# Attention over shared latents, with first exponentials ahead of the last projection and nine first norms on ScalarE

### What is the reference?

```python
h = _layernorm(x)                                   # 2048 rows of 2048, per sequence
q = rms_norm(h @ wq_a, ...) @ wq_b                  # rank 64, then 16 heads of 64 + 64
ckv = h @ wkv_a                                     # 64 latents + 64 rotary keys
kv = rms_norm(compressed_kv, ...) @ wkv_b           # 16 heads of 64 keys + 64 values
k_nope, value_states = kv[..., :64], kv[..., 64:]
q_pe, k_pe = apply_rope(q_pe), apply_rope(k_pe)     # k_pe is shared by all heads
attn = softmax(query_states @ key_states.T * 128 ** -0.5)
out = (attn @ value_states) @ wo
x = x + _layernorm(out)
x = x + _layernorm(ffn(_layernorm(x)))              # 2048 x 2048, with a gated low-rank part
```

### Which lines change?

The values are no longer computed ahead. The rows of `V` are replaced by `cK`, the normed latents themselves (64 columns and one of ones per key tile), which all heads share; they come from `cT` by a product with the identity. After the transposing DMA, a product with the value weights of two heads (`wv_b`, block-diagonal) turns the weighted latents in `woL` into values, in place, once for each pair of heads and query block. The first four exponentials use one score buffer and are issued before and between the last projection's parts; their scores touch only the first twelve key tiles. ScalarE does nine of the sixteen first norms instead of three, each issued one row tile ahead.

```diff
-ACT_NORM = (6, 10, 14)
+NG0 = 4
+ACT_NORM = (5, 6, 7, 9, 10, 11, 13, 14, 15)
+X_USES = [("R", 0), ("M", 0), ("M", 1), ("R", 1), ("C", 0), ("R", 2), ("C", 1)]
...
-        Vsb = [kmem.take(f"V{rt}", [128, 1040]) for rt in range(RT_F)]
+        cK = kmem.take("cK", [128, RT_F * 65])
+        kmem.take("spare", [128, 14500])
...
+        def buf(e):
+            return 0 if e < NG0 else (e + 1) % NS
...
             pl.wait_ge(t_PB, RT_F // GR)
+            for ph in range(2):
+                pl.dma_start(
+                    out=wv_b[ph * 64:(ph + 1) * 64, :].rearrange("p (a c) -> p a c", c=128)[
+                        :, :, ph * 64:(ph + 1) * 64],
+                    in_=wkvbv_d.rearrange("p (a b c) -> p b a c", b=2, c=64)[:, ph, :, :]).then_inc(d_wv, 16)
             pl.dma_start(out=wo_b[:, :].rearrange("p (t c) -> p t c", c=D),
...
-            def values(rt):
...
+            def latents_back(g, ps):
+                te.wait_ge(v_ct, g + 1)
+                for j in range(GR):
+                    rt = g * GR + j
+                    mm = te.matmul(ps[:, j * 64:(j + 1) * 64], cT[0:64, rt * 128:(rt + 1) * 128],
+                                   ident_b[0:64, 0:64], start=True, stop=True)
+                mm.then_inc(t_X, 1)
...
-            first_query(0)
-            first_query(1)
-            project_a(RT_F // GR - 1)
-            values(RT_F - 2 * GR + 2)
-            project_b(RT_F // GR - 1)
-            values(RT_F - 2 * GR + 3)
+            first_query(0, psP[0][:, 0:512], psP[0][:, 512:1024])
+            latents_back(2, psX[1])
+            first_query(1, psP[1][:, 512:1024], psX[0][:, :])
+            project_a(3)
...
+            def value_pair(pi, ps, queries):
+                c, p = divmod(pi, NH // 2)
+                if pi == 0:
+                    te.wait_ge(d_wv, 32)
+                te.wait_ge(d_ob[pi % NOB], 16 * (pi // NOB + 1))
+                te.wait_ge(v_qx, queries)
...
+                te.matmul(ps, wv_b[:, p * 128:(p + 1) * 128], woL[p][:, c * 512:(c + 1) * 512],
+                          start=True, stop=True).then_inc(t_V, 1)
...
                     for t in range(4):
                         mm = te.matmul(psO[i % 2][:, t * 65:(t + 1) * 65],
                                        eS[e % NE][:, j * 512 + t * 128:j * 512 + (t + 1) * 128],
-                                       Vsb[kt][:, h * 65:(h + 1) * 65], start=(kt == 0 and t == 0),
+                                       cK[:, kt * 65:(kt + 1) * 65], start=(kt == 0 and t == 0),
                                        stop=(kt == RT_F - 1), skip_group_check=True)
...
-                    if kt == 4 and i + 2 < 2 * NH:
+                    if kt == (3 if i >= 1 else 13) and i + 2 < 2 * NH:
                         query_a(i + 2)
-                    if kt == 9 and i + 2 < 2 * NH:
+                    if kt == (7 if i >= 1 else 15) and i + 2 < 2 * NH:
                         query_b(i + 2)
+                    if kt == 11 and i >= 3 and i % 2 == 1:
+                        value_pair((i - 3) // 2, psO[(i + 1) % 2][:, :], min(i + 3, 2 * NH))
...
             scores(0)
-            squares(RT_F // GR - 1)
+            te.wait_ge(v_cK, 1)
+            squares(3, psX[1])
+            project_b(3, range(0, RT_F // 2))
+            scores(1)
+            project_b(3, range(RT_F // 2, RT_F))
+            scores(2)
+            te.wait_ge(x_X, N_X + 1)
+            latents_back(3, psX[1])
...
+            attend(0)
+            scores(3)
+            attend(1)
...
+            te.wait_ge(v_qx, 2)
+            te.wait_ge(v_kp, RT_F // GR)
             te.wait_ge(v_ct, RT_F // GR)
-            values(RT_F - GR)
-            done = 0
-            for e in range(1, NG):
+            for e in range(NG0, NG):
                 scores(e)
...
+                attend(e - LAG)
...
 # ScalarE, in the loop over row tiles
-                if rt in ACT_NORM:
-                    norm(rt)
+                if rt + 1 in ACT_NORM:
+                    norm(rt + 1)
                 slab_out(rt)
...
-                if rt >= 2 * GR:
-                    values_out(rt - 2 * GR)
-            for rt in range(RT_F - 2 * GR, RT_F - GR):
-                values_out(rt)
+                if g >= 1 and rt % GR == 2:
+                    latents_out(g - 1)
...
 # VectorE, between the loop over row tiles and attention, and in attention
-            for i in range(2):
-                query(i, psP[i][:, 0:512], psP[i][:, 512:1024])
-            ve.wait_ge(v_qx, 2)
-            rope_keys(RT_F // GR - 1)
-            latents(RT_F // GR - 1)
+            rope_keys(2)
+            latents(2)
+            ve.wait_ge(v_kp, 3)
+            query(0, psP[0][:, 0:512], psP[0][:, 512:1024])
+            latents_copy(2)
+            query(1, psP[1][:, 512:1024], psX[0][:, :])
+            latents(3)
+            rope_keys(3)
+            latents_copy(3)
...
+                if i >= 3 and i % 2 == 1:
+                    value_out((i - 3) // 2, psO[(i + 1) % 2][:, :])
```

More of the change, by code:

```diff
@@ L42 @@
 NLN = 4
-ACT_NORM = (6, 10, 14)
[L44 to L55, removed]
+ACT_NORM = (5, 6, 7, 9, 10, 11, 13, 14, 15)
+X_USES = [("R", 0), ("M", 0), ("M", 1), ("R", 1), ("C", 0), ("R", 2), ("C", 1)]
 X_AT = {use: k for k, use in enumerate(X_USES)}
+N_X = len(X_USES)
 def _yarn_cos_sin(seq_len=SEQ, dim=64):
@@ L177, in build_full @@
         kmem = Stretch(nc, qmem.at, SB_HI)
-        b0 = kmem.at
+        wv_b = kmem.take("wv_b", [128, NH * 64])
+        b1 = kmem.at
         cT = kmem.take("cT", [128, SEQ])
-        Vsb = [kmem.take(f"V{rt}", [128, 1040]) for rt in range(RT_F)]
+        cK = kmem.take("cK", [128, RT_F * 65])
+        kmem.take("spare", [128, 14500])
         amem = Stretch(nc, kmem.at, SB_HI)
@@ L199, in build_full @@
         one = Stretch(nc, d0, SB_HI)
-        wkvbv_b = one.take("wkvbv_b", [64, NH * 64])
         sq = one.take("sq", [128, 512], F32)
@@ L213, in build_full @@
         slab = [one.take(f"slab{i}", [128, RT_F * 512]) for i in range(2)]
-        two = Stretch(nc, a0, b0)
+        two = Stretch(nc, a0, qmem.at)
         xr = [two.take(f"xr{i}", [128, D], F32) for i in range(2)]
-        three = Stretch(nc, b0, d0)
+        three = Stretch(nc, b1, d0)
         xr += [three.take(f"xr{i}", [128, D], F32) for i in range(2, NX)]
@@ L261, in build_full @@
         d_small, d_rope, d_wq = sem("d_small"), sem("d_rope"), sem("d_wq")
-        d_wqk, d_wkvbv, d_ident = sem("d_wqk"), sem("d_wkvbv"), sem("d_ident")
+        d_wqk, d_wv, d_ident = sem("d_wqk"), sem("d_wv"), sem("d_ident")
         d_rows, d_wqkva = sem("d_rows"), sem("d_wqkva")
@@ L278, in build_full @@
         t_PA, t_PB, t_X, x_X = sem("t_PA"), sem("t_PB"), sem("t_X"), sem("x_X")
-        v_kp, v_ct, v_VL = sem("v_kp"), sem("v_ct"), sem("v_VL")
+        v_kp, v_ct, v_cK = sem("v_kp"), sem("v_ct"), sem("v_cK")
+        t_V, v_V = sem("t_V"), sem("v_V")
         p_row = sem("p_row")
@@ L292, in build_full @@
         as_ = Ev(ST, nc, "a_self")
+        cK3 = cK[:, :].rearrange("p (t c) -> p t c", c=65)
         wq3 = wqbaug_b[0:64, 0:NH * 192].rearrange("p (h c) -> p h c", c=192)
@@ L395, in _pool @@
             pl.dma_start(out=sink_b[:, :], in_=sink_d[:, :]).then_inc(d_rope, 16)
-            pl.dma_start(out=wkvbv_b[:, :], in_=wkvbv_d[:, :]).then_inc(d_wkvbv, 16)
             pl.wait_ge(v_stat, 6)
             pl.dma_start(out=wqbaug_b[0:64, 0:NH * 192], in_=wqbaug_d[:, :]).then_inc(d_wq, 16)
-            for rt in range(RT_F):
-                pl.memset(Vsb[rt][:, :].rearrange("p (h c) -> p h c", c=65)[:, :, 64:65],
-                          1.0).then_inc(p_V1, 1)
+            pl.memset(cK3[:, :, 64:65], 1.0).then_inc(p_V1, 1)
+            pl.memset(wv_b[:, :], 0.0).then_inc(p_V1, 1)
+            pl.wait_ge(p_V1, 2)
             pl.memset(ones_b[:, :], 1.0).then_inc(p_row, 1)
@@ L446, in project_a, with project_b @@
                 mm.then_inc(t_PA, 1)
-            def project_b(g):
-                for t in range(RT_F):
+            def project_b(g, tiles=range(RT_F)):
+                for t in tiles:
                     mm = te.matmul(psB[:, :], wqkva_b[:, t * 256 + 128:(t + 1) * 256],
@@ L452, in project_b, with squares @@
                                    stop=(t == RT_F - 1), skip_group_check=True)
-                mm.then_inc(t_PB, 1)
+                    if t == RT_F - 1:
+                        mm.then_inc(t_PB, 1)
             def wait_x(k):
-                if 2 <= k < N_XA + 2:
+                if k >= 2:
                     te.wait_ge(x_X, k - 1)
[L459 to L463, removed]
+            def squares(g, ps):
                 if g == 0:
@@ L466, in squares @@
                 te.wait_ge(a_sq, g + 1)
-                wait_x(k)
-                te.matmul(psX[k % 2][:, :], blk_f[:, :], sq[:, :], start=True,
-                          stop=True).then_inc(t_X, 1)
-            def values(rt):
[L472 to L480, removed]
```

(152 more changed lines are left out.)

### What does the profiler show before the change?

The page is one execution under the profiler, slowest core; times in us unless marked ns, Lnnn a source line. Parts: engine busy times, 40 slices in busy tenths (PEclk is TensorE's granted clock), DMA queues, the critical chain, the costliest instruction groups (busy, mean ns, idle before and its releaser), DMA issues.

```text
span 589.4 us, 10335 instructions; the slowest of 8 cores (581.0 to 589.4 us)
## 1 busy us (share of the span) xinstructions
PE 485.5 (82%) x4032; PEld 258.0 (44%) x4032; DVE 318.0 (54%) x574; ACT 331.1 (56%) x362; POOL 23.9 (4%) x58
## 2 busy tenths in 40 slices
PE   0345859597999999999999998948999999999974
PEld 0222534232555555555555555423444444444431
DVE  3738983254444444444444442483768557676643
ACT  1326574836999999999999999110202102112022
POOL 3230000015000000000000000000000000000000
PEclk9999687777999999999999999979999999999988
DMA  8997710009999980000000004521323341123111
GB/s 254 253 248 264 222 64 1 1 1 143 166 180 180 171 142 10 11 11 10 11 10 11 11 10 152 187 73 37 118 61 144 96 118 73 36 79 100 38 71 71
DMA packets 35168, 56.57 MB, mean 96 GB/s; under 512 B 26800, under 2 KB 26800, under 8 KB 31024
## 3 DMA queue, kind: packets, MB, share of 16 engines
q1 hardware_dynamic: 30688, 39.86, 22.3%
q0 software_dynamic: 4432, 16.06, 16.4%
HBM read 57.29 MB, written 8.39 MB: 111 GB/s over the span
## 4 chain that ended last, share of the span: by engine, by line
ACT 42%; PE 41%; DMA 6%; DVE 6%; issue 3%; DVEq 0%; SPq 0%; ACTq 0%
ACT eS L790 38%; PE psF L636 18%; PE psW L613 8%; DMA xtmp<-x_full 6%; PE psA L443 3%; PE psP L429 2%; PE psX L478 2%; PE psB L450 2%; DVE st L868 1%; PE psF L649 1%; PE psF L646 1%; ACT slab L708 1%; PE psW L627 1%; ACT lnb L719 1%; PE psS L552 1%
## 5 line engine op out<-in xcount | busy, mean ns | idle before, releaser
L790 ACT ACTIVATE eS<-psS 128x1536 bf16<-128x1536 f32 x171 | 230.5, 1517 | 6.2 <-PE psS L552 6.1
L552 PE MATMUL psS<-QX,cT 128*128 128x512 bf16 x512 | 141.8, 386 | 15.0 <-ACT eS L790 14.8
L636 PE MATMUL psF<-Wt,lnT 128*128 128x512 bf16 x512 | 118.0, 386 | 3.8 <-DVE xr L1082 3.8
L575 PEld LDWEIGHTS psO<-V,eS 128*128 128x128 bf16 x2048 | 88.8, 98 | 45.5 <-issue 1.6
L575 PE MATMUL psO<-V,eS 128*128 128x65 bf16 x2048 | 96.4, 193 | 0.8 <-ACT eS L790 0.8
L636 PEld LDWEIGHTS psF<-Wt,lnT 128*128 128x128 bf16 x512 | 50.5, 99 | 65.1 <-issue 8.0
L429 PE MATMUL psP<-ident_b,lnb 128*128 128x128 bf16 x256 | 24.3, 271 | 46.3 <-DVE lnb L883 34.2
L552 PEld LDWEIGHTS psS<-QX,cT 128*128 128x128 bf16 x512 | 37.8, 98 | 54.8 <-ACT eS L790 28.9
L613 PE MATMUL psW<-wo_b,woL 128*128 128x512 bf16 x224 | 49.5, 379 | 4.0 <-ACT a_sb L820 3.9
L868 DVE BATCH_NORM_STATS2 st<-xtmp 128x6 f32<-128x512 f32 x64 | 39.5, 679 | 21.1 <-DMA xtmp<-x_full 21.1
L927 DVE CAST QX<-psO 64x512 bf16<-64x512 f32 x30 | 20.5, 683 | 55.2 <-PE psO L535 55.2
(11 more groups left out here) (111 smaller groups left out, 400.0 us busy)
## 6 DMA issues: line engine op xcount, KB each, us to landing
xtmp<-x_full SPq DMA_DIRECT2D x16, 1024.0 KB, 11.7
Wt<-wt POOLq DMA_DIRECT2D x16, 512.0 KB, 52.9
xr<-x_full SPq DMA_DIRECT2D x8, 1024.0 KB, 6.1
out<-xr SPq DMA_DIRECT2D x7, 1024.0 KB, 3.9
wo_b<-wo POOLq DMA_DIRECT2D x1, 4096.0 KB, 31.0
wqkva_b<-wqkva POOLq DMA_DIRECT2D x1, 1024.0 KB, 15.6
out<-xr SPq DMA_DIRECT2D x4, 256.0 KB, 2.2
agw_b<-agw POOLq DMA_DIRECT2D x1, 544.0 KB, 74.8
```

What stands on the lines that cost most here:

```text
L552: mm = te.matmul(psS[e % NS][:, j * 512:(j + 1) * 512], cT[:, kt * 128:(kt + 1) * 128], QX[i % 3][:, :], start=True, stop=True)
L575: mm = te.matmul(psO[i % 2][:, t * 65:(t + 1) * 65], eS[e % NE][:, j * 512 + t * 128:j * 512 + (t + 1) * 128], Vsb[kt][:, h * 65:(h + 1) * ...
L636: te.matmul(psF[:, c * 512:(c + 1) * 512], lnT2[q % 2][:, t * 128:(t + 1) * 128], Wt_sb[t][:, c * 512:(c + 1) * 512], start=(t == 0), stop ...
L790: ac.activation(eS[e % NE][:, 0:n], psS[e % NS][:, 0:n], AF.Exp, scale=SCALE).then_inc(a_exp, 1)._wait_ge(t_S, e + 1)
```

### How fast was the old version?

| what | before |
|---|---|
| median of 3 runs (lowest, highest) | 594.93 us (591.05, 595.31) |
| profiled execution, its own time | 590.92 us |
| span of its slowest core | 589.4 us |
| TensorE matmul busy | 485.5 us (82%) |
| ScalarE busy | 331.1 us (56%) |
| VectorE busy | 318.0 us (54%) |
| chain that ended last, by engine | ScalarE 42%, TensorE 41%, DMA 6%, VectorE 6% |
| granted TensorE clock, mean of the slowest core | 0.95 of full speed |

### What did the forecast say?

Attention was taken as bound by ScalarE's exponentials, so an earlier start shortens the kernel one for one: 16.5 us gained, about 6 and 1 us given back, stated as net -10 to -16, giving 580 us, range 569 to 590.

### Did it help?

New time over old: 1.0228, so slower.

| what | before | after |
|---|---|---|
| median of 4 runs each (lowest, highest) | 592.99 us (590.53, 595.31) | 606.38 us (606.02, 607.25) |
| ratio to before, 95% interval | | 1.0228 [1.0174, 1.0283] |
| span of the slowest core in the profile | 589.4 us (core 7) | 605.0 us (core 1) |
| first exponential to the start of the last, same cores | 132.1 to 369.3 us | 118.5 to 384.5 us |
| from the start of the last exponential to the end | 220.1 us | 220.5 us |

The kernel became slower by 13.4 us. Three lines of the profiles already say where: attention begins 13.6 us earlier (118.5 against 132.1), lasts 28.8 us longer (266.0 against 237.2), and what follows takes as long as it did (0.4 us more). Together that is 15.6 us, the difference of the two spans. So a gain of the forecast kind came, and twice as much was lost inside attention.

What follows compares the result with a forecast made beforehand.

Steps and rivals of the forecast that it cites:

- the price of the waits for transposes: In attention, TensorE's waits for transposes: usually landing in 3.3 us, once in 17.8, so one stall of about 6 us.
- The 1 us for smaller waits: In attention, stalls smaller than the one of about 6 us: 1 us more, on a TensorE with some slack under ScalarE.
- 16.5 us gained: Start of attention: the stream of exponentials begins 16.5 us earlier, shortening the kernel one for one.
- 7 given back: Inside attention, the loss set against the earlier start: one stall of about 6 us and 1 us for smaller ones.
- Net about -10 to -16: Whole kernel: the change in time after the earlier start and the losses to waits, 10 to 16 us faster.
- the stream of exponentials bounds the stage: Attention: ScalarE bounds it with 165 exponentials without a gap, 221.85 us, 1.345 us each; an earlier start shortens the kernel equally.
- the stream, counted free of gaps, begins at 124 us: Start of attention: 17 us of work after the last slab, 5.4 useful, so the start is 112 + 11.6 = 124.
- the 112 of the prediction: Before attention: last slab copy at about 112 us instead of 116.3, about 4 us earlier through the norms ahead.
- the way from there: From last slab to stream start: queries, projections, early scores, small products and key rotation, counted as 11.6 us.
- six further norms on ScalarE: Before attention: six norms (12.5 us) replace 24 value copies (13.3 us), ScalarE's total stays; norms ahead gain about 4 us.
- The strongest way to the other side: In attention: fifteen gaps over 1 us at value products, plus several stalled pairs, give 596 us; slower overall had chance 0.05.

### Why was the prediction wrong?

The prediction was 580 us and faster by over 1%; the kernel took 606.4 us, slower by 2.3%. The main cause is a wait that the change put into TensorE's program order. The value product of each pair of heads needs the pair's transpose, and the first three transposes land after 18 us, because they run beside the load of the output and feed-forward weights on the DMA engines. TensorE waits for them, the scores behind the product come late, and the stream of exponentials on ScalarE has three gaps of 7.36, 7.96 and 6.57 us, 21.9 us together. With the same products and the weights loaded in pieces between the transposes, no transpose took over 5.2 us and the time was 582.6 us. With the products one pair later in the order and the weights loaded as in the changed kernel, the slowest transpose still took 18.5 us, nobody waited, and the time was 580.7 us. The wait alone, put into the kernel before with no product at all, cost 21.4 us.

- The step that failed is the price of the waits for transposes. The prediction said that a transpose lands in 3.3 us as a rule and once in 17.8, that a pair leaves some 11 us, and so took one stall of about 6 us, with 1 us more for smaller ones. The wait was seen, its count was not. 3.3 and 17.8 us were the median and the maximum over all 16 transposes, and neither says how many are late: in the kernel before, the first four, issued during the weight load, landed after 17.1 to 17.8 us. The load lasts some 88 us. A pair takes about 15 us without a stall and about 22 us with one (the transposes were issued at 142.58, 165.34 and 187.53 us), so three stalls fit. Measured: 23.2 us, 21.9 in the three gaps and 1.3 in short ones right behind the stalls, where the prediction had 6.
- The 1 us for smaller waits, "on a TensorE that has some slack", was also too small. From the eleventh exponential on the stream loses 6.8 us in short gaps besides the stalls, and as much (6.8 us) with the weights loaded in pieces. The kernel before with the wait alone has no such loss behind its last stall. So these gaps come with the value products or with the changes in TensorE's order around them; which, is not tested.
- The forecast of 580 us does not follow from the prediction's own terms. 16.5 us gained and 7 given back make 9.5 us, from the 594.9 us then known about 585. "Net about -10 to -16" counted the stall at its lower end only, and 580 stands near the other end, as if there were none.
- That the stream of exponentials bounds the stage, and that bringing its beginning forward shortens the kernel: right. What follows the start of the last exponential took 220.1 us before and 220.5 after, and the two kernels without the three gaps are 9.5 and 11.4 us faster than the kernel before beside them (592.1 us).
- That the stream, counted free of gaps, begins at 124 us instead of 140.5: nearly right on the slowest cores, in part by luck. Ten exponentials stand before the one at 139.10 us, so it begins at 139.10 - 10 x 1.345 = 125.7 us, 14.9 us earlier instead of 16.5. The last slab copy (the last transposed rows copied out for the projections) ended at 110.0 us, 2 us before the 112 of the prediction, and the way from there took 15.7 us instead of 11.6: two errors that partly cancel.
- That six further norms on ScalarE, issued one row tile ahead, bring the last slab copy forward by some 4 us, since ScalarE's total stays: wrong in its sign. The last slab copy moved from 116.3 to 110.0 us in spite of them: with three norms on ScalarE, still one tile ahead, it ended at 103.0 us, and the kernel took 600.4 us instead of 606.4. So the missing value products and copies, with the norms one tile ahead, were worth some 13 us there, and the six norms gave 7 back (on the four cores read in all three kernels, 0, 1, 6 and 7: 9 to 14 us, and 5 to 8 back). ScalarE's total was the wrong measure. Six of its value copies had stood behind the last slab copy, while the norms stand between the slab copies, at 2.09 us each against 1.31 on VectorE, which had time left (11.58 of 20 us busy between 80 and 100 us). How much of the loss is the lower TensorE clock in that stretch (0.66 of full speed with nine norms, 0.74 with three) is open.
- The strongest way to the other side, that each product opens a gap of over 1 us and contended transposes stall several pairs, 596 us in all: its first half did not come, for with the weights in pieces no gap at a product is over 0.53 us. Its second half is what happened, and it cost more than the whole of it was thought to.

The sum, by the slowest cores: the stream begins 14.9 us earlier, the three stalls with the short gaps behind them add 23.2, the other short gaps 6.8, and what follows the last exponential 0.4. That makes 15.5 us, and the spans differ by 605.0 - 589.4 = 15.6. The two kernels without the three gaps took 582.6 and 580.7 us, close to the forecast of 580, but this does not confirm its sum: by it, a kernel without a stall gains over 15 us, and these gained 9.5 and 11.4.

### What carries over to other kernels?

When a change makes an engine wait in program order for a DMA that nobody waited for before, take the landing time from the stretch in which it will be waited for, not from the median and maximum over the whole run: a late landing that cost nothing is invisible in the chain of waits. Count how many of them fall into the load beside them (here four of sixteen, behind a maximum that looked like one), then either keep the load out of the way or place the consumer later by more than the slowest landing; here either brought 24 to 26 us. When work moves between engines that run in program order, compare where it stands in the order and who waits behind it, not the totals: here 12.5 us of norms in exchange for 13.3 us of copies cost ScalarE nothing in its total, and the kernel 6 us. And add up the terms before naming the forecast.

### What did the runs show of the hardware?

A transpose of 128 x 512 in bf16 from SBUF to SBUF landed in 2.4 to 5.2 us when the weights were loaded in pieces around it, and in 17.1 to 18.3 us as one of the first three beside a load that kept the DMA engines busy throughout (share 1.02 and more), in the kernel before as in the changed one.

Behind a stall TensorE ran at a lower clock for a while. Two stretches of the changed kernel, one right after a stall, in which TensorE had been idle for some 7 us, and one free of them (columns as in the stretches of 80 to 100 us: length, PE, PEld, DVE, ACT and POOL busy, granted clock, DMA share, GB/s):

```profile
184.00:187.00 3.00, 3.00 (x22) 1.60 (x22) 0.87 (x2) 0.98 (x1) 0.00 (x0) 0.50 1.01 164
...
230.00:380.00 150.00, 134.13 (x1670) 80.60 (x1668) 71.36 (x127) 147.17 (x109) 0.00 (x0) 1.00 0.08 16
```

After the stall the granted clock is 0.50, that is 1.2 GHz, and the value product that ends a stall takes up to 0.586 us instead of 0.376. Behind the second and the third stall there are gaps of 0.40 to 0.49 us in the exponentials before the stream is whole again; that the lower clock makes them is likely, but no run tests it.
